# A macaron block's last FFN: the last tile in two halves of its tokens

## The edit

For the last tile alone the FFN is done in two halves of 256 tokens (blocks 0 and 1, then 2 and 3), from the add of the MLP to the weighted sums. The first half's add waits only for the products of its own two banks (a second signal of TensorE in the last `down`). The hidden units of half k go to bank k and the output products to banks 2 to 5, which the MLP has left. Four transposes of one half share a bank, for two feature groups, and one copy of 512 columns takes them to `xT3`. ScalarE's order is: normalize half 0, copy its turned tokens, normalize half 1, relus 0 and 1 of half 0, copy the turned tokens of half 1, relus 2 to 7 of half 0, relus 0 to 7 of half 1. VectorE does the sums of both halves and then the four last adds. The store is issued block by block.

```diff
--- before.py
+++ after.py
@@ -1613,6 +1613,12 @@
         AHEAD3 = 3
 
 
+        HALF, LAST = TOK // 2, NT - 1
+
+        def half(k):
+            return slice(k * HALF, (k + 1) * HALF)
+
+
         d_H, d_w3 = sems("d_H d_w3")
         SMALL3 = 16 * 2
 
@@ -1645,6 +1651,10 @@
                 e.wait_ge(v_o, 4 * t + 4)
                 e.dma_start(out_v[t], Z[t % 2][:, :, :]).then_inc(d_x1[t % 2], 16)
 
+            def store_block(b):
+                e.wait_ge(v_o, 4 * LAST + b + 1)
+                e.dma_start(out_v[LAST][:, b, :], Z[LAST % 2][:, b, :]).then_inc(d_x1[LAST % 2], 16)
+
             for i in range(8, NP3):
                 e.wait_ge(v_wlo3, i - 8 + 1)
                 e.dma_start(stage3[i % 8], pieces3[i][0]).then_inc(d_stage[i % 8], 16)
@@ -1654,9 +1664,10 @@
                     store(t - 1)
                 if t + 1 < NT:
                     load_z(t + 1)
-            store(NT - 1)
-            e.wait_ge(d_x1[0], 16 * NT)
-            e.wait_ge(d_x1[1], 16 * NT)
+            for b in range(NB):
+                store_block(b)
+            e.wait_ge(d_x1[1 - LAST % 2], 16 * NT)
+            e.wait_ge(d_x1[LAST % 2], 16 * (NT + NB - 1))
 
         def pe_dense(e):
 
@@ -1725,7 +1736,34 @@
                                 (w2[0][:, m, :], w2[1][:, m, :]), m == 0, m == NM - 1)
                     if m == NM - 1:
                         released[2 + b] = v_x2, 4 * t + b + 1
+                    if m == NM - 1 and t == LAST and b == 1:
+                        r.then_inc(p_down, 1)
                 r.then_inc(p_down, 1)
+
+            def turn_half(k):
+                e.wait_ge(a_y3, 4 * LAST + 2 * k + 2)
+                for n in range(2):
+                    bk = 6 + n
+                    bank_free(bk)
+                    for i in range(4):
+                        f, b = 2 * n + i // 2, 2 * k + i % 2
+                        m = e.transpose(bank[bk][:, i * P:(i + 1) * P], H[:, b, f * P:(f + 1) * P], ident)
+                    m.then_inc(p_xt3, 1)
+                    released[bk] = a_xT3, 4 * LAST + 2 * k + n + 1
+
+            def hidden_half(k):
+                e.wait_ge(a_xT3, 4 * LAST + 2 * k + 2)
+                bank_free(k)
+                for f in range(NF):
+                    m = e.matmul(bank[k][:, 0:HALF], win[:, f, :], xT3[:, f, half(k)], start=f == 0, stop=f == NF - 1)
+                m.then_inc(p_win, 1)
+
+            def out_half(k):
+                e.wait_ge(v_g3, 8 * (LAST + k) + 8)
+                for b in (2 * k, 2 * k + 1):
+                    bank_free(2 + b)
+                    e.matmul(bank[2 + b][:, :], g3[:, b * P:(b + 1) * P], wout[:, :],
+                             start=True, stop=True).then_inc(p_wout, 1)
 
             def ffn(t, m):
 
@@ -1754,8 +1792,11 @@
                     turn_h(t + 1, 2)
                     turn_h(t + 1, 3)
                 down(t, NM - 1)
-            for m in range(4, 10):
-                ffn(NT - 1, m)
+            for k in range(2):
+                turn_half(k)
+                hidden_half(k)
+            for k in range(2):
+                out_half(k)
 
         def act_dense(e):
 
@@ -1813,6 +1854,30 @@
                     if 8 * t + h >= 2:
                         e.wait_ge(v_g3, 8 * t + h - 1)
                     e.activation(relu3[h % 2][:, :], bank[6][:, :], ACT.Relu, bias=b1t[:, h:h + 1],
+                                 scale=w1t[:, h:h + 1]).then_inc(a_relu3, 1)
+
+            def normalize_half(k):
+                e.wait_ge(v_nm3, LAST + k + 1)
+                for b in (2 * k, 2 * k + 1):
+                    e.wait_ge(o_zx, 4 * LAST + b + 1)
+                    e.activation(H[:, b, :], Z[LAST % 2][:, b, :], ACT.Identity, bias=nm3[:, b:b + 1],
+                                 scale=rs3[:, b:b + 1]).then_inc(a_y3, 1)
+
+            def turned_half(k):
+                for n in range(2):
+                    e.wait_ge(p_xt3, 4 * LAST + 2 * k + n + 1)
+                    if k == 0 and n == 0:
+                        e.wait_ge(p_win, NT + LAST)
+                    e.activation(xT3[:, 2 * n:2 * n + 2, half(k)],
+                                 bank[6 + n][:, :].rearrange("p (f x) -> p f x", f=2), ACT.Copy).then_inc(a_xT3, 1)
+
+            def relus_half(k, *hs):
+                for h in hs:
+                    n = 8 * (LAST + k) + h
+                    if h == 0:
+                        e.wait_ge(p_win, NT + LAST + k + 1)
+                    e.wait_ge(v_g3, n - 1)
+                    e.activation(relu3[h % 2][:, half(k)], bank[k][:, 0:HALF], ACT.Relu, bias=b1t[:, h:h + 1],
                                  scale=w1t[:, h:h + 1]).then_inc(a_relu3, 1)
 
             def split(i):
@@ -1853,8 +1918,13 @@
                 if t + 1 < NT:
                     h_turned(t + 1, 2)
                     h_turned(t + 1, 3)
-            for m in range(2, 8):
-                ffn(NT - 1, m)
+            normalize_half(0)
+            turned_half(0)
+            normalize_half(1)
+            relus_half(0, 0, 1)
+            turned_half(1)
+            relus_half(0, 2, 3, 4, 5, 6, 7)
+            relus_half(1, 0, 1, 2, 3, 4, 5, 6, 7)
 
         def dve_dense(e):
 
@@ -1918,6 +1988,37 @@
                 e.wait_ge(p_wout, 4 * (NT + t) + b + 1)
                 e.wait_ge(o_xb3, 4 * t + b + 1)
                 e.tensor_tensor(Z[t % 2][:, b, :], bank[6 + b % 2][:, :], Z[t % 2][:, b, :], ALU.add).then_inc(v_o, 1)
+
+            def add_half(k):
+                e.wait_ge(p_down, NM * NT + k)
+                for b in (2 * k, 2 * k + 1):
+                    e.wait_ge(o_sb, 4 * LAST + b + 1)
+                    e.tensor_tensor(Z[LAST % 2][:, b, :], bank[2 + b][:, :], Z[LAST % 2][:, b, :],
+                                    ALU.add).then_inc(v_x2, 1)
+
+            def mean_half(k):
+                e.wait_ge(v_bn3, 4 * LAST + 2 * k + 2)
+                e.wait_ge(a_y3, 4 * LAST)
+                for b in (2 * k, 2 * k + 1):
+                    m = e.bn_aggr(mv3[:, b, :], stats3[:, b, :])
+                m.then_inc(v_ag3, 1)
+
+            def shift_half(k):
+                c = slice(2 * k, 2 * k + 2)
+                e.wait_ge(o_rs3, 2 * (LAST + k) + 2)
+                e.scalar_tensor_tensor(nm3[:, c], mv3[:, c, 0], -1.0, rs3[:, c], ALU.mult, ALU.mult).then_inc(v_nm3, 1)
+
+            def sums_half(k):
+                g = g3[:, half(k)]
+                for h in range(8):
+                    n, r = 8 * (LAST + k) + h, relu3[h % 2][:, half(k)]
+                    e.wait_ge(a_relu3, n + 1)
+                    if h == 0:
+                        e.wait_ge(p_wout, 4 * (NT + LAST))
+                        e.tensor_scalar(g, r, w2t[:, 0:1], b2t[:, 0:1], ALU.mult, ALU.add).then_inc(v_g3, 1)
+                    else:
+                        e.wait_ge(v_g3, n)
+                        e.scalar_tensor_tensor(g, r, w2t[:, h:h + 1], g, ALU.mult, ALU.add).then_inc(v_g3, 1)
 
             def split(i):
                 e.wait_ge(a_whi3, i + 1)
@@ -1963,9 +2064,22 @@
                 if t + 1 < NT:
                     h_low(t + 1, 2)
                     h_low(t + 1, 3)
-                add_mlp(t)
-            for m in range(10):
-                ffn(NT - 1, m)
+                if t < LAST:
+                    add_mlp(t)
+            for k in range(2):
+                add_half(k)
+                if k:
+                    shift_half(0)
+                stats(LAST, 2 * k)
+                stats(LAST, 2 * k + 1)
+                mean_half(k)
+            shift_half(1)
+            for k in range(2):
+                sums_half(k)
+            for b in range(NB):
+                e.wait_ge(p_wout, 4 * (NT + LAST) + b + 1)
+                e.wait_ge(o_xb3, 4 * LAST + b + 1)
+                e.tensor_tensor(Z[LAST % 2][:, b, :], bank[2 + b][:, :], Z[LAST % 2][:, b, :], ALU.add).then_inc(v_o, 1)
 
         def pool_dense(e):
 
@@ -1992,6 +2106,14 @@
                 e.wait_ge(o_rs3, 2 * t + 1)
                 e.tensor_tensor(rs3[:, :], rs3[:, :], neg_half, ALU.pow).then_inc(o_rs3, 1)
 
+            def deviation_half(k):
+                c = slice(2 * k, 2 * k + 2)
+                e.wait_ge(v_ag3, LAST + k + 1)
+                e.wait_ge(a_y3, 4 * LAST)
+                e.tensor_scalar(rs3[:, c], mv3[:, c, 1], LN_EPS, None, ALU.add).then_inc(o_rs3, 1)
+                e.wait_ge(o_rs3, 2 * (LAST + k) + 1)
+                e.tensor_tensor(rs3[:, c], rs3[:, c], neg_half[:, 0:2], ALU.pow).then_inc(o_rs3, 1)
+
             def add_bout(t, b):
                 e.wait_ge(a_y3, 4 * t + b + 1)
                 e.tensor_tensor(Z[t % 2][:, b, :], Z[t % 2][:, b, :], boutb[:, :], ALU.add).then_inc(o_xb3, 1)
@@ -2008,9 +2130,10 @@
                     add_x1(t, b)
                 if t + 1 < NT:
                     inverse_root(t + 1)
-            deviation(NT - 1)
+            for k in range(2):
+                deviation_half(k)
             for b in range(NB):
-                add_bout(NT - 1, b)
+                add_bout(LAST, b)
 
```

## The program it belongs to

```python
def ffn(x):                      # M = 64, INNER = 16
    s = einsum('btd,dm->btm', x, Win) + bin_
    h = relu(s[..., None] * W1 + b1)
    g = einsum('btmh,mh->btm', h, W2) + b2
    return einsum('btm,md->btd', g, Wout) + bout

x = x + 0.5 * ffn(layernorm(x))
x = x + layer(layernorm(x))      # rmsnorm, gated delta attention, then
                                 # h = gelu(rmsnorm(x) @ w1 + b1) @ w2 + b2, residuals
x = x + 0.5 * ffn(layernorm(x))  # the part that the change touches
```

## Baseline

| what | value |
|---|---|
| time, median of 3 runs | 3386.58 us (3380.63 to 3386.67) |
| the profiled execution's own time | 3387.23 us |
| its span | 3385.4 us |
| busy: PE, DVE, ACT, POOL | 95%, 54%, 39%, 35% of the span |
| mean granted TensorE clock | 0.978 |
| last PE product of the MLP ends | 3348.06 us |
| stats L1890, x4 | from 3350.49, 2.46 us |
| aggregates L1897, x4 | from 3352.98, 0.38 us |
| transposes L1683, x16 | from 3358.01, 3.83 us |
| copies of the turned tokens L1807, x4 | 0.60 us each |
| last add L1920 | from 3380.05, 0.69 us |

### Its profile

How to read it: one execution, slowest core, us unless ns; L and a number is a source line. 1 busy time by engine, 2 the same in 40 slices (tenths; PEclk the granted TensorE clock), 3 DMA queues, 4 the chain that set the end, 5 groups by cost and what they waited for, 6 DMA issues and landing times.

```text
span 3385.4 us, 150170 instructions
## 1 busy us (share of the span) xinstructions
PE 3209.2 (95%) x68430; PEld 2584.0 (76%) x68430; DVE 1837.2 (54%) x2956; ACT 1308.6 (39%) x2646; POOL 1191.6 (35%) x1209
## 2 busy tenths in 40 slices
PE   3999999999968999999999999999999999999997
PEld 2777777777757888888888777877777787777785
DVE  4778787878748888888423333233333323323332
ACT  4544444444412333333343334333333433333332
POOL 0335555555526666666211222111122211122220
PEclk7999999999978999999999999999999999999998
DMA  3354545555465777666651110101110010111000
GB/s 98 105 152 153 155 149 161 148 163 146 143 204 171 222 220 224 212 197 206 196 180 35 38 38 13 38 26 38 38 38 31 20 38 25 38 38 38 19 32 25
DMA packets 388817, 356.00 MB, mean 105 GB/s; under 512 B 58208, under 2 KB 321632, under 8 KB 385632
## 3 DMA queue, kind: packets, MB, share of 16 engines
q1 hardware_dynamic: 386352, 351.86, 33.6%
q10 hardware_dynamic: 2224, 0.90, 0.1%
HBM read 184.65 MB, written 153.09 MB: 100 GB/s over the span
## 4 chain that ended last, share of the span: by engine, by line
PE 58%; DVE 4%; issue 2%; DMA 2%; ACT 1%; SPq 0%; DVEq 0%; POOL 0%; ACTq 0%
PE bank L236 12%; PE bank L234 12%; PE bank L235 12%; PE bank L1250 12%; PE bank L1295 5%; DVE g L1914 3%; PE bank L1700 2%; PE bank L1691 2%; DMA ringB<-heads_scratch 1%; PE bank L1683 1%; PE bank L1674 1%; DVE g L1910 1%; ACT relu L1815 0%; DMA Z<-z_scratch 0%; DVE sysf L1491 0%
## 5 line engine op out<-in xcount | busy, mean ns | idle before, releaser
L1880 DVE TENSOR_TENSOR glo<-gl,gh 128x512 fp32r<-128x512 f32 x256 | 194.3, 759 | 889.2 <-ACT gh L1789 887.5
L1785 ACT ACTIVATE gl<-bank,b1m 128x512 f32<-128x512 f32 x256 | 176.0, 687 | 758.8 <-PE bank L236 754.0
L234 PE MATMUL bank<-h,w_hi 128*128 128x512 f32 x1024 | 420.8, 411 | 0.1
L234 PE MATMUL bank<-w_hi,gh 128*128 128x512 f32 x1024 | 404.5, 395 | 14.1 <-DVE glo L1880 14.1
L236 PE MATMUL bank<-h,w_lo 128*128 128x512 f32 x1024 | 400.8, 391 | 0.0
L236 PE MATMUL bank<-w_hi,glo 128*128 128x512 f32 x1024 | 400.4, 391 | 0.0
L235 PE MATMUL bank<-h,w_hi 128*128 128x512 f32 x1024 | 398.8, 389 | 0.0
L235 PE MATMUL bank<-w_lo,gh 128*128 128x512 f32 x1024 | 398.7, 389 | 0.0
L1250 PE MATMUL bank<-ringA 32*32 32x32 f32 x16512 | 241.4, 196 | 6.0 <-issue 5.0
L234 PEld LDWEIGHTS bank<-w_hi,gh 128*128 128x128 f32 x1024 | 192.2, 188 | 59.5 <-DVE glo L1880 20.9
L235 PEld LDWEIGHTS bank<-h,w_hi 128*128 128x128 f32 x1024 | 193.2, 189 | 49.4 <-issue 10.8
(11 more groups left out here) (183 smaller groups left out, 7111.8 us busy)
## 6 DMA issues: line engine op xcount, KB each, us to landing
ringB<-heads_scratch SPq DMA_DIRECT2D x257, 192.0 KB, 2.8
ringA<-heads_scratch SPq DMA_DIRECT2D x260, 128.0 KB, 2.3
X<-in_L_attn_x SPq DMA_DIRECT2D x16, 1024.0 KB, 9.5
x_scratch<-X SPq DMA_DIRECT2D x16, 1024.0 KB, 4.5
heads_scratch<-vb SPq DMA_DIRECT2D x16, 1024.0 KB, 5.2
heads_scratch<-qk SPq DMA_DIRECT2D x16, 1024.0 KB, 6.7
heads_scratch<-kb SPq DMA_DIRECT2D x16, 1024.0 KB, 5.2
heads_scratch<-kbuf SPq DMA_DIRECT2D x16, 1024.0 KB, 7.2
```

Of the source, the lines that this page charges most:

```text
L234: e.matmul(o, lhs[0], rhs[0], start=first, stop=False)
L1785: e.activation(gl[k][:, :], bank[1 - k][:, :], ACT.Gelu_apprx_tanh, bias=b1m[:, m:m + 1]).then_inc(a_gl, 1)
L1880: e.tensor_tensor(gh[k][1][:, :], gl[k][:, :], gh[k][0][:, :], ALU.subtract).then_inc(v_gl, 1)
```

## Timing with the edit

Change in run time: -0.28%.

The changed kernel took 3377.7 us (median of 7, 3373.17 to 3380.84) against 3386.58 us before. The ratio is 0.9972 with a 95% interval of 0.9962 to 0.9982, so the kernel is 6.1 to 12.9 us faster. The profiled execution took 3376.38 us, its span is 3374.6 us, 10.8 us under the span before. In both traces the last product of the MLP starts at 3347.66 us and ends at 3348.06 us. All of the 10.8 us lies behind it: the tail went from 37.3 to 26.5 us. That it ends at the same time in both is chance: in the eight traces of this study it ends between 3343.76 and 3353.30 us, so every tail is counted from its own end of that product.

The account below looks back on a forecast made before the run. The prediction took one dependent chain behind the last MLP product as the bound. Gains of 5.3 us (sums ending earlier), 3 (output products and last add) and 1.7 (store) sum to 10 us: 3376.5 us, range 3371 to 3380.

Parts of the forecast that it names:

- What bounds the tail: After the last MLP product, one chain of dependences with nearly everything on the critical path, 3348.1 to 3385.4 us.
- The start of the sums: Ahead of the weighted sums: the first relu, at 3366.3 us before, starts near 3357.2, about 9 us earlier.
- the projection of the first half: Ahead of the sums: the projection shrinks by 1.85 us, its 3.70 us halved.
- its case for no change at all: Narrow VectorE steps cost nearly as much as wide ones (+4 us), TensorE slow already in the projections (+4 us): 3384 us.
- The root on GpSimd: Ahead of the sums: GpSimd's root of 1.05 us doesn't shrink with half the tokens.
- The turn with its copies: Ahead of the sums: the turns with their copies shrink by 1.5 us.
- The sums: Weighted sums on VectorE: 16 steps take 9.0 us against 6.6, ending near 3368.4 us against 3373.7, 5.3 us gained.
- a wait of 1.7 us: Between steps 2 and 3 of the sums, VectorE waits about 1.7 us while ScalarE copies the second half's turned tokens.
- A narrow step: One weighted-sum step over 256 columns takes 0.58 us, against 0.855 before.
- The output products: Behind the sums: two products remain, 3.4 us of 6.3 at the slow pace; with the last add about 3 us gained.
- The store: At the end: the last store is 256 KB, not 1024, about 2.6 us instead of 4.2, 1.7 us gained.

## Afterwards

### Why the prediction was right, and what in it was wrong

The forecast was 3376.5 us, 10 us faster, and the kernel took 3377.7 us against 3386.58 (ratio 0.9972, 0.9962 to 0.9982). The main cause is the work in halves through the otherwise serial tail behind the last MLP product, which went from 37.3 to 26.5 us in the traces. With the output products in four banks and the store in blocks, but no halves, the kernel could not be told from the one before: ratio 0.9995 (0.9986 to 1.0005), a gain of 4.7 us at most, where the whole change gained 6.1 us at least.

**What bounds the tail: right.** The prediction said that the change acts only behind the last MLP product, where one chain of dependent steps sets the time. All of the difference lies behind the last MLP product. The projection waits for a chain of add, statistics, root, normalization, turn, and each engine idles while another works. Half the width lets the first relu start at 10.7 us after that product and not at 18.2.

**The start of the sums: 9 us earlier forecast, 7.5 measured.** The term that failed is the projection of the first half. It was put at half of 3.70 us, so 1.85 us shorter, but took 3.63 us and gained 0.1 us: TensorE had idled 4.4 us before the turn, and over turn and projection it was granted a clock of 0.52, nearly all of it at the 1.2 GHz level, where the whole projection before had met 1.00. The prediction had the slow pace only in its case for no change at all. With TensorE kept busy through the idle time by five products that nobody reads, the projection took 1.99 us and the first relu came at 8.2 us. Two terms went the other way. The root on GpSimd was said not to shrink, but over 128x2 it took 0.71 us, over 128x4 1.05. The turn with its copies went from 4.52 us (3358.01 to 3362.53) to 2.65 us (3352.41 to 3355.06), 1.9 us less and not 1.5; both turns ran at the slow pace, which cost the new one a further 0.9 us (1.97 us for eight transposes, 1.09 with TensorE kept busy).

**The sums: 9.0 us and a wait of 1.7 us forecast; nearly right.** A narrow step took 0.59 us from start to start (0.58 forecast; sixteen of these are 9.3 us, not 9.0). The wait for ScalarE's copies of the second half was 0.87 us and not 1.7. From first relu to last sum passed 10.6 us, against 11.2 forecast. The narrow steps almost eat what the overlap brings: with whole sums behind both halves' projections the last sum ended at 21.9 us, with halved sums at 20.9 to 21.7. What the halved sums buy, by the traces, is that two of the four output products can run beneath them.

**The output products: 3.4 us at the slow pace forecast, 2.0 measured.** The step that failed is the pace. The prediction took that of before, 0.86 us a record, where TensorE had idled 7.4 us. After, the first half's products start 4.7 us before the second's, and the clock was 1.00 when those came. That isn't sure to hold: in a second trace of the same kernel the last two took 2.39 us. With all four products held back to the end, behind 6.6 us of idle time, they took 5.33 us, and 3.70 with TensorE kept busy ahead of them. So the gain of 4.3 us behind the last sum, forecast as 3, is two products taken off the path and a faster pace.

**The store: 1.7 us forecast, 2.1 measured.** From the last add to the end of the span passed 2.53 us, 4.66 before; with the block store on the kernel without halves 2.5 too. By the Trainium skill, "DMA: Bandwidth & Descriptors", the table of two cost components in its section on the anatomy of one DMA issued by GpSimd, a transfer costs about 2.0 us fixed and a part that grows with its bytes. The traces agree in kind but not in size, for stores that SyncE issues: 4.2 us for 1024 KB and 2.1 us for 256 KB, issue to landing; a line through the two, an estimate, has 1.4 us at zero bytes and not 2.0, and here the measurement decides.

**The errors cancelled, and that the total came so close is in part luck.** The last sum came 4.3 us earlier and not 5.3; products and last add gave 4.3 and not 3, the store 2.1 and not 1.7. The sum, 10.8 us in the traces, is in proportion closer to the forecast 10 than any of the three parts to its own.

**What stays open.** Single executions of one kernel spread over 4 to 10 us. In the traces much of that lies ahead of the tail: the last MLP product ended between 3343.76 and 3353.30 us, while the tail of the changed kernel was 26.5 us in both of its traces. The differences of 2 to 4 us between variants of the change (all output products late 3378.45 us, whole sums 3380.07, TensorE kept busy before the turn 3373.8, the change itself 3377.7 and 3375.89) lie within the intervals. They rest on one trace for each variant, in which the clock changes level at its own places. No run separates the halving itself from the earlier signal for the first two banks, with which the first add started 1.4 us earlier (3346.73 and not 3348.09). That the gain needs the halves is shown by timed runs; how it divides among the steps is shown by traces alone.

### What to carry to other kernels

When a tail of dependent steps has no other work to fill it, cut it in two along the tokens, and ask of each cut what it lets run beneath something else: here, by the traces, the cut of the sums paid through the output products that slid under them, not by the sums. Count the width's price too, 0.59 us for 256 columns against 0.855 for 512. Store the blocks as they come, since only the last one's landing is on the path. And price a TensorE burst behind a pause at its slow pace; products that nobody reads, put into the pause, took 1.9 us off this tail in the one trace of them; the times can't confirm it.

### What the hardware showed that I had not expected

- The same program meets TensorE's clock in other places in each execution. A projection of eight records behind the same sequence took 3.70 us in one trace and 5.87 us in another; the first turn of the changed kernel took 1.97 us and 1.11 us. By the Trainium skill, "TensorE: Matmul & The Clock Gate", part 1 on the clock gate, the gate has just two states, and the same kernel finds a different number of slow matmuls from run to run. The traces agree: records of 512 columns stand 0.43 or 0.85 us apart, but for the one at a change of level.
- The clock doesn't fall at once when TensorE stops. In the first trace of the changed kernel it fell within the pause (0.71 from 3351.00 to 3352.40 us), and the turn and the projection behind it were both slow. In the second trace the granted clock was 1.00 through the whole pause and fell only between 3351 and 3352 us, at the end of the turn; the turn at 3350.25 ran fast (1.11 us), and the projection behind it was slow (3.78 us). So a short burst after a pause may escape and the next one pay. The rows of that second trace (granted clock third from the end):

```profile
3346.00:3350.00 4.00, 0.00 (x0) 0.00 (x0) 3.93 (x11) 1.32 (x2) 0.94 (x2) 1.00 0.01 2
3350.00:3351.00 1.00, 0.75 (x7) 0.75 (x8) 0.12 (x2) 0.26 (x2) 0.70 (x2) 1.00 0.00 0
3351.00:3352.00 1.00, 0.37 (x4) 0.11 (x1) 0.73 (x1) 1.00 (x2) 1.00 (x2) 0.60 0.00 0
3352.00:3355.80 3.80, 3.72 (x9) 2.89 (x10) 0.50 (x1) 1.55 (x3) 3.80 (x4) 0.50 0.00 0
```

- GpSimd's power (the root of the variance) over 128x2 took 0.71 us and over 128x4 1.05 us, so an operation of so few elements still grows with its columns: 0.17 us for each, an estimate from these two.
